# A decoder layer's expert rows moved by indirect DMAs instead of one-hot matmuls, with wider expert tiles and two-part q and k

### What is the reference?

```python
q, k = _rope((x @ Wq + bq).reshape(b, t, 16, 16), (x @ Wk + bk).reshape(b, t, 4, 16), t)
scores = einsum('bhtd,bhTd->bhtT', qh, kh) / sqrt(16.0)           # float32
attn = einsum('bhtT,bhTd->bhtd', softmax(scores + causal_bias), vh) @ Wo + bo
x = _layernorm(x + attn)

expert_ids = minimum(clip(token_ids, 0, 12499) // 3125, 3)
for e in range(4):                                                # ctx is Wg, Wu and Wd at once
    y = einsum('bsf,df->bsd', silu(x @ ctx[e].T) * (x @ ctx[e].T), ctx[e])
    out = where((expert_ids == e)[..., None], y, out)
x = _layernorm(x + out)

logits = x @ W_gate.T                                             # top 2 of 8, softmaxed
moe = sum(rw) * (x @ W_expert)
x = _layernorm(x + relu(x @ W_up.T) @ W_down.T + moe)
```

### What does the change do?

- The steps slots, slot_row, put, back and scatter are gone. Slot numbers are kept as integers (slot_at). For each sequence, two indirect DMAs from GpSimd (spread) write the rows of x1 to their slots in a DRAM buffer, two plain DMAs (sort_in) read the buffer back in slot order, and eight transposes (gather) put it into the shape the experts need. After the experts, four plain DMAs (sort_out) write the outputs to DRAM, and two indirect DMAs (collect) read each token's row. The four DRAM buffers are filled with zeros at the start (clear, zero).
- Tiles have 64 slots: 7 tiles in four groups (the last half full) in place of 11 tiles in three, and 7 weight fetches a sequence in place of 11.
- q and k have two float32r parts in place of three bfloat16 parts, three products on 48 partitions; heads 0 to 7 stand on partitions 0 to 47, heads 8 to 15 on 64 to 111. The steps rest and mid go; low is one subtraction after high.
- x1 has two buffers, and all five lists of ORDER are new.

```diff
-QPARTS = (0, 0, 0, 1, 1, 2)
-KPARTS = (0, 1, 2, 0, 1, 0)
+QPARTS = (0, 0, 1)
+KPARTS = (0, 1, 0)
+HALF = 64
+GH = G // 2
-TS = 32
+TS = 64
-GROUPS = ((0, 1), (2,))
-RING = 16
+NGRP = -(-SLOTS // P)
+GROUPS = ((0, 1), (2, 3))
+RING = 14
...
-        qk_parts = sb("qk_parts", [P, 2, 3, 3, S], BF16)
-        q_st = sb("q_st", [KQ + 1, 2, H, S], BF16)
-        k_st = sb("k_st", [KQ + 1, 3, G, S], BF16)
+        qk_parts = sb("qk_parts", [P, 2, 3, 2, S], F32R)
+        q_st = sb("q_st", [P, 2, HB, S], F32R)
+        k_st = sb("k_st", [P, 3, GH, S], F32R)
...
-        x1, x2 = sb("x1", [P, NT, D]), sb("x2", [P, NT, D])
+        x1, x2 = sb("x1", [P, 2, NT, D]), sb("x2", [P, NT, D])
+        x1_slots, y_tok = sb("x1_slots", [P, 2, NGRP, D]), sb("y_tok", [P, NT, D])
+        in_slots = [nc.dram_tensor(f"in_slots{b}", (SLOTS, D), F32).ap() for b in range(BY_DMA)]
+        out_slots = [nc.dram_tensor(f"out_slots{b}", (SLOTS, D), F32).ap() for b in range(BY_DMA)]
...
+        def low(eng, b, i):
+            rows = slice(0, P if i else KVW)
+            eng.wait_ge(s["hi_part"], 3 * b + i + 1)
+            if b >= 2:
+                eng.wait_ge(moved[i][b % 2], moved_count(i) * (b // 2))
+            eng.tensor_tensor(qk_parts[rows, b % 2, i, 1, :], qk_rot[rows, i, :],
+                              qk_parts[rows, b % 2, i, 0, :].bitcast(F32), ALU.subtract)\
+               .then_inc(s[lo_parts(b, i)[0]], 1)
...
+                elif name == "zero":
+                    sp.wait_ge(s["cleared"], 1)
+                    for dst in in_slots:
+                        sp.dma_start(dst.rearrange("(p n) d -> p (n d)", p=P) if SLOTS % P == 0 else
+                                     dst.rearrange("n d -> (n d)").rearrange("(p q) -> p q", p=P),
+                                     zeros).then_inc(s["zeroed"], 16)
+                elif name == "sort_in":
+                    sp.wait_ge(spread[c], 16 * NT * (b // 2 + 1))
+                    if b >= 2:
+                        sp.wait_ge(s["gather_mm"], ND * (b - 1))
+                    full = SLOTS // P
+                    load(x1_slots[:, c, 0:full, :], in_slots[b][0:full * P, :].rearrange("(n p) d -> p n d", p=P),
+                         sorted_in[c])
+                    load(x1_slots[0:SLOTS - full * P, c, full, :], in_slots[b][full * P:SLOTS, :], sorted_in[c])
+                elif name == "sort_out":
+                    wait_shared(sp, ("down", b, i))
+                    for grp in GROUPS[i]:
+                        n = tile_rows(grp)
+                        sp.dma_start(out_slots[b][grp * P:grp * P + n, :], y_ex[0:n, grp, :])\
+                          .then_inc(sorted_out[c], 16)
...
                     for m, h in enumerate(hs):
-                        last = pe.matmul(out[:, m, :], q_st[0:KQ, c, R * g + h, q0:q0 + P],
-                                         k_st[0:KQ, b % 3, g, 0:nk], start=False, stop=(h == hs[-1]),
+                        rows = slice(HALF * (g // GH), HALF * (g // GH) + KQ)
+                        last = pe.matmul(out[:, m, :], q_st[rows, c, R * (g % GH) + h, q0:q0 + P],
+                                         k_st[rows, b % 3, g % GH, 0:nk], start=False, stop=(h == hs[-1]),
                                          skip_group_check=True)
...
-                    for t in range(NT):
-                        last = pe.matmul(ps[:, 0:SLOTS], x1[:, t, i * P:(i + 1) * P], put[:, t, :],
-                                         start=(t == 0), stop=(t == NT - 1))
+                    pe.wait_ge(sorted_in[c], 32 * (b // 2 + 1))
+                    for grp in range(NGRP):
+                        n = tile_rows(grp)
+                        last = pe.transpose(ps[:, grp * P:grp * P + n], x1_slots[0:n, c, grp, i * P:(i + 1) * P],
+                                            ident[0:n, 0:n])
                     last.then_inc(s["gather_mm"], 1)
...
-                elif name == "scatter":
-                    ps = take_shared(pe, step)
-                    pe.wait_ge(s["back_done"], b + 1)
-                    for n in range(2):
-                        wait_shared(pe, ("down", b, n))
-                    for grp in range(3):
-                        n = tile_rows(grp)
-                        last = pe.matmul(ps[:, 0:D], back[0:n, grp, i * P:(i + 1) * P], y_ex[0:n, grp, :],
-                                         start=(grp == 0), stop=(grp == 2))
-                    last.then_inc(s["scatter_mm"], 1)
...
-                    dve.tensor_tensor(z[:, 1, i, :], ps[:, 0:D], x1[:, i, :], ALU.add).then_inc(read, 1)
-                    dve.wait_ge(read, value)
+                    dve.wait_ge(collected[c], 16 * NT * (b // 2 + 1))
+                    dve.tensor_tensor(z[:, 1, i, :], y_tok[:, i, :], x1[:, c, i, :], ALU.add)\
+                       .then_inc(s["y_sum_done"], 1)
...
+                elif name == "spread":
+                    pool.wait_ge(s["plan_done"], SLOTTED)
+                    pool.wait_ge(s["x1_done"], NT * b + i + 1)
+                    pool.wait_ge(s["zeroed"], 16 * BY_DMA)
+                    pool.indirect_dma_start(in_slots[b], bass.IndirectOffsetOnAxis(ap=slot_at[:, i, b:b + 1], axis=0),
+                                            x1[:, c, i, :], None).then_inc(spread[c], 16)
+                elif name == "collect":
+                    pool.wait_ge(sorted_out[c], 16 * NGRP * (b // 2 + 1))
+                    if b:
+                        pool.wait_ge(s["y_sum_done"], NT * (b - 1) + i + 1)
+                    pool.indirect_dma_start(y_tok[:, i, :], None, out_slots[b],
+                                            bass.IndirectOffsetOnAxis(ap=slot_at[:, i, b:b + 1], axis=0))\
+                        .then_inc(collected[c], 16)
```

TensorE's new list ends, from the last attention output projection on:

```diff
+        ("wo", 3, 1), ("expert", 2, 0), ("expert", 2, 1), ("x2t", 1, 0), ("x2t", 1, 1), ("ffn", 0, 1),
+        ("hidt", 2, 0), ("hidt", 2, 1), ("up", 1, 0), ("down", 2, 0), ("down", 2, 1), ("gather", 3, 0),
+        ("gather", 3, 1), ("gate", 1, 0), ("gate", 1, 1), ("expert", 3, 0), ("expert", 3, 1), ("ffn", 1, 0),
+        ("hidt", 3, 0), ("hidt", 3, 1), ("down", 3, 0), ("down", 3, 1), ("x2t", 2, 0), ("x2t", 2, 1),
+        ("ffn", 1, 1), ("gate", 2, 0), ("gate", 2, 1), ("up", 2, 0), ("ffn", 2, 0), ("x2t", 3, 0), ("ffn", 2, 1),
+        ("x2t", 3, 1), ("gate", 3, 0), ("gate", 3, 1), ("up", 3, 0), ("ffn", 3, 0), ("ffn", 3, 1),
```

More of the change, by code:

```diff
@@ L110 @@
[L110 to L114, removed]
@@ L120 @@
[L120 to L124, removed]
@@ L125 @@
[L125 to L134, removed]
+        ("max", 0, 10), ("project", 2, 0), ("max", 0, 11), ("max", 1, 0), ("max", 1, 1), ("maxrow", 0, 0),
@@ new lines @@
+        ("heads", 1, 1), ("max", 2, 9), ("max", 2, 10), ("project", 3, 3), ("attnt", 1, 0), ("max", 2, 11),
+        ("max", 3, 0), ("attnt", 1, 1), ("max", 3, 1), ("maxrow", 2, 0), ("max", 3, 2), ("wo", 1, 0), ("wo", 1, 1),
+        ("gather", 0, 0), ("max", 3, 3), ("max", 3, 4), ("gather", 0, 1), ("probs", 2, 0), ("max", 3, 5),
+        ("probs", 2, 1), ("max", 3, 6), ("probs", 2, 2), ("max", 3, 7), ("probs", 2, 3), ("expert", 0, 0),
+        ("probs", 2, 4), ("probs", 2, 5), ("expert", 0, 1), ("max", 3, 8), ("max", 3, 9), ("probs", 2, 6),
@@ new lines @@
+        ("probs", 2, 7), ("max", 3, 10), ("max", 3, 11), ("probs", 2, 8), ("probs", 2, 9), ("hidt", 0, 0),
+        ("hidt", 0, 1), ("probs", 2, 10), ("maxrow", 3, 0), ("probs", 2, 11), ("down", 0, 0), ("down", 0, 1),
+        ("pv", 2, 0), ("probs", 3, 0), ("gather", 1, 0), ("gather", 1, 1), ("probs", 3, 1), ("pv", 2, 1),
+        ("expert", 1, 0), ("expert", 1, 1), ("heads", 2, 0), ("probs", 3, 2), ("heads", 2, 1), ("probs", 3, 3),
+        ("hidt", 1, 0), ("attnt", 2, 0), ("attnt", 2, 1), ("probs", 3, 4), ("probs", 3, 5), ("wo", 2, 0),
@@ L222 @@
 SHARED = 4
-SHARED_USES = {"rank": 1, "slots": 1, "project": 1, "maxrow": 1, "pv": 1, "heads": 1, "attnt": 1, "wo": 1, "gather": 1, "expert": 1,
-               "hidt": 1, "down": 1, "scatter": 1, "x2t": 1, "up": 1, "gate": 1, "ffn": 1}
+SHARED_USES = {"rank": 1, "project": 1, "maxrow": 1, "pv": 1, "heads": 1, "attnt": 1, "wo": 1, "gather": 1, "expert": 1,
+               "hidt": 1, "down": 1, "x2t": 1, "up": 1, "gate": 1, "ffn": 1}
 def shared_use():
@@ L286, in decoder_layer @@
         tile_expert = sb("tile_expert", [1, B, NTILE], I32)
-        put = sb("put", [P, NT, SLOTS])
-        back = sb("back", [P, 3, S])
         x_bo = sb("x_bo", [P, B * NT, D])
@@ L390, in tile_rows, with even_blocks @@
             return min(P, SLOTS - grp * P)
+        def even_blocks(grps):
+            if tile_rows(grps[0]) == tile_rows(grps[-1]):
+                return ((tile_rows(grps[0]), slice(grps[0], grps[-1] + 1), 0, len(grps)),)
+            return tuple((tile_rows(grp), slice(grp, grp + 1), n, 1) for n, grp in enumerate(grps))
         def by_tiles(pe, ps, b, lhs, grps):
@@ L411, in load, with move, wait_old_scores @@
                 sp.dma_start(dst, src).then_inc(signal, 16)
-            def move(b, i, parts):
```

(101 more changed lines are left out.)

314 lines of the change are left out of this document (150 added, 164 removed), and 14 rows, old and new, of the table ORDER.

### What does the profiler show before the change?

The page is one execution under the profiler, slowest core; times in us unless marked ns, Lnnn a source line. Parts: engine busy times, 40 slices in busy tenths (PEclk is TensorE's granted clock), DMA queues, the critical chain, the costliest instruction groups (busy, mean ns, idle before and its releaser), DMA issues.

```text
span 177.0 us, 3711 instructions
## 1 busy us (share of the span) xinstructions
PE 150.0 (85%) x1136; PEld 101.7 (57%) x1136; DVE 128.0 (72%) x328; ACT 75.7 (43%) x172; POOL 63.0 (36%) x111
## 2 busy tenths in 40 slices
PE   6529776266979999999999999999999989995870
PEld 2329633115634876565888646674676965973850
DVE  1596899996797797958888874576647664847663
ACT  3331311571643577734266646771455033620310
POOL 6022414991570175400376111658001332006003
PEclk9975999955899999999999999999999999999698
DMA  4913468545513685425547740147740560100101
GB/s 117 302 38 89 141 198 290 151 135 116 146 27 80 201 241 137 127 73 129 161 105 220 224 139 0 32 146 206 220 118 2 168 192 29 34 0 0 59 2 59
DMA packets 21907, 21.47 MB, mean 121 GB/s; under 512 B 3008, under 2 KB 16128, under 8 KB 21888
## 3 DMA queue, kind: packets, MB, share of 16 engines
q1 hardware_dynamic: 21888, 21.24, 42.0%
HBM read 16.22 MB, written 1.05 MB: 98 GB/s over the span
## 4 chain that ended last, share of the span: by engine, by line
PE 40%; issue 25%; POOL 8%; DVE 7%; DMA 5%; SPq 3%; ACT 1%; POOLq 0%; DVEq 0%
PE shared L398 6%; PE sc_ps L571 5%; DMA w_dn<-in_w_dn 5%; PE shared L582 5%; POOL rstd L1123 5%; PE max_ps L543 4%; PE shared L645 3%; DVE mx L997 3%; PE shared L606 2%; POOL veps L1118 2%; SPq L424 2%; PE shared L637 2%; PE shared L676 2%; PE shared L591 1%; PE max_ps L539 1%
## 5 line engine op out<-in xcount | busy, mean ns | idle before, releaser
L997 DVE TENSOR_REDUCE mx<-max_ps 128x2 f32<-128x512 f32 (+1 forms) x48 | 31.1, 683 | 6.3 <-PE max_ps L543 6.3
L720 ACT ACTIVATE probs<-sc_ps 128x512 f32<-128x512 f32 x48 | 26.9, 597 | 14.1 <-PE sc_ps L571 13.9
L1151 POOL TENSOR_SCALAR_AFFINE_SELECT probs<-probs 128x512 f32<-128x512 f32 x32 | 20.5, 652 | 24.1 <-ACT probs L720 23.8
L398 PE MATMUL shared<-w_ex,xg 128*32 128x256 f32 x352 | 22.7, 381 | 0.0
L1118 POOL TENSOR_SCALAR veps<-mv 128x1 f32<-128x1 f32 x24 | 5.9, 244 | 43.7 <-DVE mv L849 43.7
L571 PE MATMUL sc_ps<-q_st,k_st 97*128 97x512 bf16 x48 | 17.2, 416 | 4.2 <-DMA q_st<-neg_mx 3.7
L1140 POOL TENSOR_TENSOR qk_parts<-qk_rest,qk_parts 128x256 bf16<-128x256 f32 (+1 forms) x12 | 8.0, 668 | 32.4 <-ACT qk_parts L741 32.4
L543 PE MATMUL max_ps<-k_st,q_st 96*128 96x128 bf16 (+1 forms) x128 | 18.5, 250 | 0.0
L398 PEld LDWEIGHTS shared<-w_ex,xg 128*32 128x32 f32 x352 | 11.3, 110 | 9.2 <-issue 1.7
L1123 POOL TENSOR_TENSOR rstd<-veps,half_power 128x1 f32<-128x1 f32 x24 | 13.5, 562 | 2.0
L543 PEld LDWEIGHTS max_ps<-k_st,q_st 96*128 96x128 bf16 x128 | 11.5, 100 | 4.0 <-issue 0.8
(11 more groups left out here) (118 smaller groups left out, 322.8 us busy)
## 6 DMA issues: line engine op xcount, KB each, us to landing
w_ex<-in_w_ex SPq DMA_DIRECT2D x44, 256.0 KB, 3.0
q_st<-qk_parts SPq DMA_DIRECT2D x48, 64.0 KB, 2.6
xt<-in_x_t SPq DMA_DIRECT2D x4, 256.0 KB, 3.5
x_bo<-in_x SPq DMA_DIRECT2D x1, 1024.0 KB, 5.9
out<-late SPq DMA_DIRECT2D x8, 128.0 KB, 1.7
k_st<-qk_parts SPq DMA_DIRECT2D x24, 32.0 KB, 2.3
tabs<-in_tabs SPq DMA_DIRECT2D x1, 385.5 KB, 4.8
w_qk<-in_w_qk SPq DMA_DIRECT2D x3, 128.0 KB, 4.3
```

The costliest lines, as they stand in the source:

```text
L398: last = pe.matmul(ps[TS * t:TS * (t + 1), n * D:(n + 1) * D], lhs[:, k, TS * j:TS * (j + 1)], w_ex[:, (NTILE * b + j) % RING, k, :], star ...
L720: act.activation(probs[:, i, :], sc_ps[n % 2][:, :], ACT.Exp, scale=SCALE)\
L997: dve.tensor_reduce(mx[:, c, int(u > 0), h:h + nh], max_ps[n % 2][:, :].rearrange("p (h k) -> p h k", h=nh), AX.X, ALU.max).then_inc(s["ma ...
L1151: pool.affine_select(out=block_p, in_=block_p, compare_op=ALU.is_ge, fill=0.0, base=0, pattern=[[0, R], [1, P]], channel_multiplier=-1)\
```

### How long did it take before?

| | before |
|---|---|
| time, median of 3 (us) | 179.46 (179.28 to 180.46) |
| profiled execution, its own time (us) | 178.75 |
| its span (us) | 177.0 |
| PE, TensorE matmuls, busy (us, share of span) | 150.0, 85% |
| PE weight loads, overlapping | 101.7, 57% |
| DVE, VectorE | 128.0, 72% |
| ACT, ScalarE | 75.7, 43% |
| POOL, GpSimd | 63.0, 36% |
| DMA, mean busy share of the 16 engines | 42.0% |
| DMA moved (MB) | 21.47 |
| mean granted TensorE clock, of full speed | 0.937 |

### What happened to the run time?

Run time went up by 11.7%.

The changed kernel takes 203.25 us, the kernel before beside it 179.37 us: slower by 11.7% (ratio 1.117, 95% interval 1.106 to 1.129).

A forecast was written before the change was run, and what follows sets the result against it. TensorE was taken to bound the kernel from about 60 to 160 us, the last sequence's step order its end. 179.5 - 7 (net TensorE work) - 2 (earlier scores) + 3 (exposed transfers) gave about 173 us, 80% between 164 and 183.

The forecast's parts named there:

- The score matmuls on float32r may load weights more slowly, which I put at 4 us for the 128-column ones.: Score matmuls of q and k: slower float32r weight loads cost 4 us, leaving 7 us net of the 11 us saving.
- At the full granted clock.: TensorE from about 60 to 160 us: its matmuls leave no gap at the full granted clock.
- 11 us less TensorE work from scatter, slots, gather and experts.: TensorE: scatter 10.6, slot broadcasts 2.2 and gather 5.9 us saved; expert passes 7.3 and hidden-row transposes 0.5 us added.
- The expert pass: Expert stage: four rounds take 3.6 us in place of three in 2.72; over eight passes 7.3 us come back.
- The gather's transposes: Gather before the experts: four transposes take 0.45 us where a half cost 1.19, saving 5.9 us over eight halves.
- the transposes of the hidden rows: Hidden rows in the expert stage: a second transpose adds about 0.5 us.
- 3 us exposed at the end.: Last sequence: DRAM round trips outlast the other TensorE work, perhaps 8 us behind each crossing; 3 us exposed, removed scatter counted.
- The four landings in a row: Rows to DRAM and back twice: four transfers with their issue, some 12 us of latency per sequence, covered for sequences 0 to 2.
- First scores 2 us sooner.: Start of the kernel: the shorter q and k split, two steps for four, may let first scores begin 2 us sooner.
- The way to slower: Score matmuls and last sequence: two slowdowns together give about 186 us; slower by over 1% had chance 0.25.
- the 128-column float32r matmuls: Score matmuls, in the slower case: float32r matmuls of 128 columns run at the float32 rate, adding 10 us.
- a GpSimd held by indirect DMAs: Last sequence, in the slower case: indirect DMAs hold GpSimd so long that it waits 8 us more.

### Why was the prediction wrong?

It forecast 173 us (164 to 183) and a gain; the kernel took 203.25 us where the one before took 179.37.

**The main cause is the split of q and k into float32r parts that stand on 48 partitions.** The changed kernel took 1.117 times the time of the kernel before. With two bfloat16 parts on 96 partitions in their place, and the rest of the change as it was, it took 183.9 us, 1.019 times (1.007 to 1.031). So type and height together, with the halved bytes of the moves, are 9.8 points of the 11.7. With bfloat16 on the same 48 partitions it took 188.2 us, 1.05 times, in a single execution, so how the points divide between type and height isn't shown. The mirror of it: the kernel before, with nothing changed but the maxima's matmuls put on 48 of their 96 partitions (three of six products left out), went from 179.1 to 192.1 us (one execution).

The score matmuls at the full clock, as the chains of waits have them, show both halves of the cause (us; those on 48 partitions stand behind a matmul on 128, and the masks beside them behind one on 48):

| | mask + four of 128 columns | two of 256 | one of 512 |
|---|---|---|---|
| before: bfloat16, 96 partitions | 0.22 + 0.23 | 0.22 | 0.22 |
| bfloat16, 48 | 0.32 + 0.33 | 0.32 | 0.32 |
| float32r, 112 | 0.23 + 0.40 | 0.24 | 0.23 |
| after: float32r, 48 | 0.32 + 0.59 | 0.43 | 0.43 |

1. *"The score matmuls on float32r may load weights more slowly, which I put at 4 us for the 128-column ones."* This is the step that failed. The loads are slower, but the term had no row behind it, though the trace of the kernel before shows float32r loads (192 ns in the projections, 98 for the maxima's bfloat16 ones), and it was sized for one shape and one cause. By the table, four 128-column matmuls cost 0.36 us more (16 groups), two of 256 columns 0.21 (32 pairs), a mask behind a half-height matmul 0.10 (35 of the 48), a probability matmul behind a full-height one 0.21 (17 of the 48; one behind another half-height matmul adds 0.23, hardly more than before). The counts are from the order of TensorE's matmuls. 5.8 + 6.7 + 3.5 + 3.6 gives an estimate of about 20 us of matmul spacing where 4 were allowed. As busy time at the full clock the kernel gained 10.4 us of work in all, the savings already taken off.

   One load of float32r weights takes twice the time of a bfloat16 one, as the loads of the maxima show, after and before (shortest, median, longest, ns). The height isn't the reason: on 112 partitions the median is 200 ns with float32r and 99 with bfloat16.

```profile
L601 PEld LDWEIGHTS max_ps<-k_st,q_st x128: 182/188/335, 19.3 to 107.0; 48*128 48x128 f32 x128
```

```profile
L543 PEld LDWEIGHTS max_ps<-k_st,q_st x128: 95/98/151, 20.6 to 101.4; 96*128 96x128 bf16 x128
```

   At full height that shows only where the matmul is too short to cover it (0.40 against 0.23 us for four of 128 columns; 0.23 against 0.22 for one of 512). On 48 partitions it shows at every change of height, by the next point. The Trainium skill (TensorE: Matmul & The Clock Gate, Weight-path perf modes) says that the fast weight load is on for 128 weights of a type other than FP32; the 188 and 98 ns agree with it, if float32r, which the profile lists as f32, counts as FP32 there.

2. *Height wasn't in the sum at all.* Rows of 96 partitions were carried over to matmuls of 48. At each change between a matmul on all partitions and one on 48, either way, the weights of the second aren't loaded while the first runs: after a mask that started at 82.98 us the load of the maxima began at 83.30, and in the kernel before both began at 63.34. So each change adds about one load: 0.10 us into bfloat16 (the mask, the same instruction in both kernels, went from 0.22 to 0.32) and 0.20 into float32r. Two float32r probability matmuls in a row, with no change between them, took 0.66 us: 0.43 and 0.23. And on 112 partitions, too, such a matmul took 0.43 us (0.32 with bfloat16) where a transpose of 64 rows stood ahead. The kernel before paid the same where a mask followed an expert pass, whose weights have 32 columns (0.32 us, in its chain at 73.61 us). The Trainium skill (TensorEngine Tiling (Array Packing), Tiling Modes) says that changing the tiling mode drains the engine; the starts of these loads agree, if a matmul on 48 partitions counts as another mode than one on 128.

3. *"At the full granted clock."* The prediction read the clock from the stretch of 60 to 160 us and took it for the new score matmuls too; the clock was a term that it put at nothing. In the changed kernel TensorE was busy 98% of the time from 20 to 40 us, most of it with score matmuls on 48 partitions and their masks, at a granted clock of 0.50. Work done at the lower level added 25.8 us, before 8.3: 17.5 us more, beside 10.4 us of more work and 6.9 us less of idle time. It isn't the type: the bfloat16 kernel on 48 partitions had 0.50 and 0.51 from 20 to 60 us, and the kernel before with only its maxima on 48 fell from 0.88 and 0.86 to 0.61 and 0.50. It isn't the new order either: with two bfloat16 parts on 96 partitions and that order the changed kernel had 0.74 and 0.83.

   The changed kernel, its variants and the kernel before with its maxima on 48 all fell to the lower level between 18 and 25 us, with gaps in TensorE's work shortly ahead. The four variants with score matmuls on 96 or 112 partitions were back at the full level 7 to 17 us later; the changed kernel was back after 30 us, and low again for 13 us from about 52 us on; the bfloat16 kernel on 48 and the kernel before with its maxima on 48 were back after 41 us. In the changed kernel it rose behind steps on 128 partitions (projections from 45.9 to 48.6 us; values, projections and products with them from 59.0 to 66 us). From 66 us on its score matmuls, now mixed with such steps, ran at the full clock.

4. *11 us less TensorE work from scatter, slots, gather and experts.* The terms held in part. The expert pass came out at 3.60 us, as forecast. The gather's transposes took 1.36 us in the second sequence (1.21 in the first and third), not 0.9, and the transposes of the hidden rows 1.39, before 0.76, where 0.5 us in all had been allowed for the growth. Both sets hold transposes of 64 rows, for the half-full last group, and so two changes of height each time: full ones in a row took 0.11 us each, one of 64 rows behind a full one 0.20, a full one behind that 0.26. By these rows the saving is 10.6 + 2.2 + 4.1 - 7.0 - 2.5 = 7.4 us. With two bfloat16 parts on 96 partitions only 3.7 us of it appeared as less work, and the kernel was 1.9% slower (0.7 to 3.1%). In its profiled execution (186.69 us) the lower clock added 7.6 us more than in the kernel before and TensorE idled 4.1 us longer: there the saving was spent.

5. *3 us exposed at the end.* Near. From the moment when TensorE had run out of queued work to the end took 18.8 us (179.2 to 198.0), before 15.6 (161.4 to 177.0). The granted clock of the last stretch was lower too (0.74, before 0.85), so not all of the 3.2 us need be transfers. The four landings in a row (2.7, 3.2, 1.9 and 3.4 us) make 11.2, where some 12 had been put. With two bfloat16 parts on 96 partitions another wait for DRAM came earlier, 10 us from the first sequence's x1 to the transposes of its slots, 5.4 us of it for an indirect DMA to land. How much of the lost saving goes to that wait, to the new order or to the clock was not separated by a run.

6. *First scores 2 us sooner.* Right: the first mask matmul started at 18.8 us, before 20.6. The maxima that followed were the slow ones.

7. *The way to slower* (186 us) named the 128-column float32r matmuls and a GpSimd held by indirect DMAs. The first was near the mark in direction (0.15 us each, before 0.06), but the longer matmuls behind a change of height doubled too. The second didn't happen: an indirect DMA held GpSimd for about 1.0 us, 16 of them, and GpSimd was busy 39% of the span.

### What carries over to other kernels?

Fewer products in a matmul weren't a saving here where they left the partitions half empty: 512 columns took 0.22 us on 96 partitions and on 112, and a half-height matmul paid for a weight load at each change of height (0.1 us for bfloat16, 0.2 for float32r) and, where TensorE had little else to do, stayed at the lower clock. Read a matmul's price only from rows of the same height, type, column count and neighbour, and the clock from a stretch with the same matmuls. Before putting a transfer in place of a matmul, add up issue and landing of every hop and look for the work that stands behind each.

### What did the runs show of the hardware?

- A granted clock of 0.50 for a stretch (20 to 40 us) in which TensorE was 98% busy, mostly with score matmuls on 48 partitions and their masks. The changed kernel with bfloat16 on 96 or 112 partitions had 0.74 to 0.83 from 20 to 60 us. With float32r on 112 it had 0.60 and 0.74, with three parts on 96 it had 0.59 and 0.76, both with longer waits for moves (TensorE busy 15.1 and 9.4 us of the first 20).
- Behind a matmul on 128 partitions, a float32r matmul of 512 columns took 0.43 us on 49 partitions and 0.23 on 112; behind one on 49 partitions it took 0.23 on 49 too. With bfloat16 it took 0.32, 0.22 and 0.22.
- Where a matmul on 48 partitions followed one on 128, its weight load began when the matmul ahead had run through (82.98 and 83.30 us); on 96 and 112 partitions it began together with the matmul ahead (63.34 us for both in the kernel before, 97.05 us for both with float32r on 112). A bfloat16 load took 97 to 99 ns, a float32r load 188 on 48 partitions and 200 on 112.
- SyncE issued one move every 0.6 us; with 24 of them in a row the issuing itself was on the chain for over 10 us, in the kernel that had three parts in the new order.
- An indirect DMA of 128 rows of 1 KB took GpSimd about 1.0 us and landed after 2.4 to 5.4 us.
